# Cross attention and a low-rank expert layer: inputs laid out by the host, the last two score units moved into the step before, the last chunk in halves

### Which function is being tuned?

```
# x, ctx: 128 batches x 64 tokens x 128
# layer 1: x = x + cross_attention(layernorm(x), ctx), 16 heads of 8
q, k, v = relu(ln(x) @ Wq.T), relu(ctx @ Wk.T), relu(ctx @ Wv.T)
A = softmax(8**-0.5 * q k^T) ; x = x + A v
# layer 2: z = layernorm(x); gates of a batch from the mean over its tokens
h = relu(mean(z) @ gw1.T + gb1); gates = softmax(top2(h @ gw2.T + gb2)) over 8 experts
# q, k, v and o are each: rank-16 factors of the two chosen experts beside a full matrix
f(x) = x @ Wm.T + sum_e gate_e * (((x @ V_e.T) * S_e) @ U_e.T) + b
q, k, v = f_q(z) * 8**-0.5, f_k(z), f_v(z)
out = f_o(softmax(q k^T) v)
x = x + out
```

### What was edited?

The host hands over arrays in other layouts: the input with the four pairs of a row side by side (2 KB pieces instead of 512 B), the context already transposed, all weights already transposed in one array, six bias and scale columns in one, and the output is taken in the layout of the input. With that the transposes of weights and context on TensorE and their copies on ScalarE are gone; the weights come in two transfers, the second behind the first three chunks' stores and loads. Score units 6 and 7 of chunk g+2 move from early in step g+1 to the end of step g, behind the transposes of the second couple; the maxima are split, turned, copied and stored at the start of step g+1, ahead of the key ranks and of the gate scaling. The last chunk's transposes, rank products, outputs and store are done in two halves in two PSUM banks, the first half inside the last step. Nothing else of the arithmetic changes; the mean's 1/64 is applied in the gate's activation.

```diff
...
-            load(Chunk(0))
-            for n in range(3):
-                weight(n, d_w3)
-            load(Chunk(1))
+            sp.dma_start(wT[:, 0:3, :], weights[:, 0:3, :]).then_inc(d_w3, 16)
+            load_x(Chunk(0))
+            load_cT(Chunk(0))
+            load_x(Chunk(1))
+            load_cT(Chunk(1))
             load_x(Chunk(2))
-            for n in range(3, NW):
-                weight(n, d_w)
-            load_ctx(Chunk(2))
+            load_cT(Chunk(2))
             load_x(Chunk(3))
-            gate_vectors()
...
-            load_ctx(Chunk(3))
+            load_cT(Chunk(3))
             ones_in(2)
             get_k(Chunk(2))
             get_q(Chunk(2))
-            bias_vectors()
-            rank_vectors()
+            sp.dma_start(wT[:, 3:NW, :], weights[:, 3:NW, :]).then_inc(d_w, 16)
+            vectors()
             load_x(Chunk(5))
             for s in STEPS:
-                if of(s.ahead, 0):
-                    load_ctx(s.ahead)
-                if of(s.ahead, 1):
+                if s.ahead is not None:
                     load_cT(s.ahead)
                 if of(s.far, 0):
                     load_x(s.far)
+                if s.turned is not None and s.g > 0:
+                    shift_in(s.turned)
                 if of(s.prep, 0):
                     put_k(s.prep)
                 if of(s.prep, 1):
                     put_q(s.prep)
-                if s.turned is not None:
+                if s.g == 0:
                     shift_in(s.turned)
                 if of(s.prep, 0):
                     put_q(s.prep)
...
                     store_z(s.done)
                 if of(s.done, 1):
                     store(s.done)
-            store(LAST)
+            for couple in range(2):
+                sp.wait_ge(e_out, couple + 1)
+                pairs = slice(2 * couple, 2 * couple + 2)
+                sp.dma_start(out_rows[LAST.c].rearrange("r (p f) -> r p f", f=D)[:, pairs], osb[LAST.k][:, pairs, :]).then_inc(d_out[LAST.k], 16)
             for k in range(2):
-                sp.wait_ge(d_out[k], 16 * NC // 2)
+                sp.wait_ge(d_out[k], 16 * NC // 2 + (16 if k == LAST.k else 0))
...
-            base(LAST)
+            pool.wait_ge(q_ps, 2 * NC)
+            pool.wait_ge(k_ps, 2 * NC)
+            nc.gpsimd.tensor_tensor(last_xo[:], x1[:, LAST.c * NP:LAST.c * NP + NP, :],
...
-            def ctx_turned(c):
-                act.wait_ge(cT_ps, c.n + 1)
-                nc.scalar.copy(cT[c.r][:].rearrange("f (r j) -> f r j", j=NP),
-                               pa[1][:].rearrange("f (j r) -> f r j", j=NP)).then_inc(cT_ok, 1)
+            def scale_weights(*names):
+                for name in names:
+                    nc.scalar.mul(wT[:, WI[name], :], wT[:, WI[name], :], SCALE).then_inc(w_done, 1)
...
+            def last_turned(couple):
+                act.wait_ge(e_aT, couple + 1)
+                nc.scalar.copy(last_attT[:, half_cols(couple)], last_bank[couple][:, half_cols(couple)]).then_inc(e_aT_ok, 1)
...
-            first_weights()
+            act.wait_ge(d_w3, 16)
+            scale_weights("wq")
             ahead_apply(Chunk(0), range(NP))
             for j in range(3):
                 c = Chunk(j)
-                ctx_turned(c)
+                first_part(c, "k")
                 x_turned(c)
-                if j == 2:
-                    other_weights()
-                first_part(c, "k")
                 first_part(c, "q")
...
             for s in STEPS:
                 a, p, d, t, v = s.att, s.prep, s.done, s.turned, s.val
                 exps(a, 0)
-                if of(p, 0):
-                    ctx_turned(p)
                 exps(a, 1)
                 if of(p, 0):
+                    first_part(p, "k")
                     x_turned(p)
+                if t is not None and s.g > 0:
+                    maxT(t)
                 if s.gate_end is not None:
                     gate_exp(s.gate_end)
                 if of(s.ahead, 0):
                     ahead_apply(s.ahead, range(0, 2))
-                if of(p, 0):
-                    first_part(p, "k")
                 exps(a, 2, 3)
                 if s.gate is not None:
                     gate_hidden(s.gate)
                 if s.g == 8:
-                    act.wait_ge(d_vec, 11 * 16)
-                    nc.scalar.mul(qbs_c[:], qb_c[:], SCALE).then_inc(w_done, 1)
+                    act.wait_ge(d_vec, 6 * 16)
+                    nc.scalar.mul(qbs_c[:], qb_c, SCALE).then_inc(qb_done, 1)
+                    act.wait_ge(d_w, 16)
+                    scale_weights("qW", "qU")
                 if p is not None:
                     first_part(p, "q")
                 if of(p, 1):
                     first_part(p, "k")
                 products(a, 0)
                 exps(a, 4)
-                if t is not None:
+                if s.g == 0:
                     maxT(t)
                 exps(a, 5)
                 if of(s.ahead, 0):
...
                 exps(a, 6, 7)
                 if of(d, 0):
                     z_turned(d)
+                if a.n == LAST.n:
+                    last_turned(0)
                 products(a, 1)
                 if of(v, 0):
                     values(v)
-            att_turned(LAST)
+            last_turned(1)
...
+            def last_rank(couple):
+                dve.wait_ge(e_xv, couple + 1)
+                first = LAST.c * 2 * NP + NP * couple
+                nc.vector.tensor_tensor(last_xv[:, half_cols(couple)].rearrange("e (b t) -> e b t", t=S),
+                                        last_bank[couple][:, half_cols(couple)].rearrange("e (b t) -> e b t", t=S),
+                                        sg["o"][:, first:first + NP].rearrange("e (b o) -> e b o", o=1).broadcast_to([128, NP, S]),
+                                        ALU.mult).then_inc(e_xv_ok, 1)
+            def last_result(couple):
+                dve.wait_ge(e_o, couple + 1)
+                dve.wait_ge(e_xo, 1)
+                dve.wait_ge(d_out[LAST.k], (NC // 2 - 1) * 16)
+                pairs = slice(2 * couple, 2 * couple + 2)
+                nc.vector.tensor_tensor(osb[LAST.k][:, pairs, :].rearrange("t p f -> t (p f)"), last_bank[couple][:, half_cols(couple)],
+                                        last_xo[:, pairs, :].rearrange("t p f -> t (p f)"), ALU.add).then_inc(e_out, 1)
...
                 if s.g == 0:
                     rest(p, "k")
                     rest(p, "q")
-                    for u in range(6):
+                    for u in range(8):
                         maxima(t, u)
+                if t is not None:
+                    max_parts(t)
                 if of(p, 1):
                     gate_rank(p, "q", pa[1])
-                if t is not None:
-                    maxima(t, 6)
-                    maxima(t, 7)
-                if of(p, 1):
                     gate_rank(p, "k", pa[0])
-                if t is not None:
-                    max_parts(t)
                 if s.gate_end is not None:
                     gate_weights(s.gate_end)
                 if p is not None and s.g > 0:
...
                 if m is not None:
                     maxima(m, 4)
                     maxima(m, 5)
-                if of(d, 1):
+                if a.n == LAST.n:
+                    last_rank(0)
+                    divide(a, 1)
                     result(d)
-                divide(a, 1)
-            gate_rank(LAST, "o", pa[1])
-            result(LAST)
+                    last_result(0)
+                elif of(d, 1):
+                    result(d)
+                    divide(a, 1)
+                else:
+                    divide(a, 1)
+                if m is not None:
+                    maxima(m, 6)
+                    maxima(m, 7)
+            last_rank(1)
+            last_result(1)
...
             def cross_keys(c):
-                pe.wait_ge(cT_ok, c.c + 1)
+                pe.wait_ge(d_cT[c.r], c.w * 16 + 16)
+                if after(c.n):
+                    pe.wait_ge(k_r, c.n)
+                if after(c.c - 4):
+                    pe.wait_ge(zT_ok, c.c - 4)
...
+            def last_turn(couple):
+                pe.wait_ge(att_ok, LAST.n * 2 + (couple + 1))
+                if couple == 0:
+                    pe.wait_ge(v_ok, 2 * NC)
+                    pe.wait_ge(mT_ok, 2 * NC)
+                for p in range(2 * couple, 2 * couple + 2):
+                    last = nc.tensor.transpose(last_bank[couple][:, 128 * p:128 * p + 128], att[LAST.k][:, p, :], ident[:])
+                last.then_inc(e_aT, 1)
+            def last_ranks(couple):
+                pe.wait_ge(e_aT_ok, couple + 1)
+                nc.tensor.matmul(last_bank[couple][:, half_cols(couple)], W("oV"), last_attT[:, half_cols(couple)],
+                                 start=True, stop=True).then_inc(e_xv, 1)
+            def last_output(couple):
+                pe.wait_ge(e_xv_ok, couple + 1)
```

(140 more changed lines are left out.)

80 lines of the change are left out of this document (17 added, 63 removed).

### What does the profiler show before the change?

One profiled execution on the slowest core, in us unless ns is written; L12 is line 12 of the kernel. 1 busy time (PEld: TensorE's weight loads), 2 busy tenths in 40 slices (PEclk: granted clock), 3 DMA queues, 4 the chain that ended last, 5 costly groups with the idle time before them and its releaser, 6 DMA issues.

```text
span 650.2 us, 23583 instructions
## 1 busy us (share of the span) xinstructions
PE 602.8 (93%) x9754; PEld 435.3 (67%) x9754; DVE 471.2 (72%) x1253; ACT 327.6 (50%) x655; POOL 209.2 (32%) x323
## 2 busy tenths in 40 slices
PE   5628999999999999999999999999999999999995
PEld 2416777777777776666667667667766776676784
DVE  4835888888888887778777777576757666675753
ACT  4614788778888876645443332342333233323351
POOL 6422455554445533333212211220222022112010
PEclk9957999999999998999999999999999999999999
DMA  7994789989999887575687458546844774476111
GB/s 185 257 268 126 185 232 241 238 230 247 232 234 243 226 223 198 161 181 150 180 208 176 131 109 206 145 117 153 195 144 101 183 173 136 106 190 157 39 38 33
DMA packets 131511, 113.43 MB, mean 174 GB/s; under 512 B 17805, under 2 KB 113997, under 8 KB 128333
## 3 DMA queue, kind: packets, MB, share of 16 engines
q1 hardware_dynamic: 131206, 111.88, 67.6%
q10 hardware_dynamic: 198, 0.05, 0.1%
HBM read 64.05 MB, written 46.14 MB: 169 GB/s over the span
## 4 chain that ended last, share of the span: by engine, by line
PE 80%; DVE 5%; issue 5%; ACT 4%; DMA 3%; SPq 1%; POOL 1%; ACTq 0%; DVEq 0%
PE ps_s L1083 19%; PE ps_av L1117 10%; PE ps_s L1103 8%; PE ps_a L1022 5%; PE ps_a L1023 4%; PE ps_av L1126 3%; PE ps_a L1051 3%; PE ps_a L1066 3%; PE ps_a L1018 3%; PE ps_a L1012 2%; PE ps_a L1045 2%; PE ps_a L1030 2%; PE ps_a L1052 2%; PE ps_a L1067 2%; PE ps_a L987 2%
## 5 line engine op out<-in xcount | busy, mean ns | idle before, releaser
L633 ACT ACTIVATE prob<-ps_s 128x512 f32<-128x512 f32 x256 | 144.2, 598 | 113.7 <-PE ps_s L1103 112.4
L778 DVE TENSOR_REDUCE mx<-ps_s 128x8 f32<-128x512 f32 x256 | 164.9, 687 | 10.6 <-PE ps_s L1083 7.2
L1083 PE MATMUL ps_s<-kbd,qst 96*64 96x128 bf16 x2048 | 143.6, 294 | 12.1 <-ACT mxT L618 7.7
L1083 PEld LDWEIGHTS ps_s<-kbd,qst 96*64 96x64 bf16 x2048 | 104.3, 124 | 54.9 <-issue 37.3
L1103 PEld LDWEIGHTS ps_s<-qst,kbd 102*128 102x128 bf16 x2048 | 85.9, 117 | 44.1 <-issue 39.1
L1103 PE MATMUL ps_s<-qst,kbd 102*128 102x64 bf16 x2048 | 91.9, 199 | 11.2 <-DMA qst<-mxT 10.7
L453 POOL CAST qpart<-q_rest 128x512 bf16<-128x512 f32 x32 | 19.5, 610 | 226.7 <-DVE q_rest L756 226.7
L1117 PEld LDWEIGHTS ps_av<-prob,vbd 128*18 128x18 f32 x4096 | 60.3, 98 | 35.4 <-issue 21.1
L1117 PE MATMUL ps_av<-prob,vbd 128*18 128x64 f32 x4096 | 82.1, 221 | 0.5 <-issue 0.3
L808 DVE TENSOR_TENSOR att<-ps_av,rden 64x128 f32<-64x128 f32 x256 | 73.9, 289 | 4.8
L640 ACT COPY av_sb<-ps_av 128x512 f32<-128x512 f32 x64 | 37.5, 586 | 64.4 <-PE ps_av L1117 64.0
(11 more groups left out here) (125 smaller groups left out, 910.6 us busy)
## 6 DMA issues: line engine op xcount, KB each, us to landing
kbd<-k_parts_dram SPq DMA_DIRECT2D x64, 384.0 KB, 6.8
qst<-q_parts_dram SPq DMA_DIRECT2D x96, 256.0 KB, 5.5
k_parts_dram<-kpart SPq DMA_DIRECT2D x32, 384.0 KB, 2.6
q_parts_dram<-qpart SPq DMA_DIRECT2D x32, 384.0 KB, 3.2
k_parts_dram<-kpart SPq DMA_DIRECT2D x32, 256.0 KB, 2.8
x<-in_x_dram SPq DMA_DIRECT2D x16, 256.0 KB, 6.4
ctx_sb<-in_ctx_dram SPq DMA_DIRECT2D x16, 256.0 KB, 6.4
k_parts_dram<-kpart SPq DMA_DIRECT2D x32, 128.0 KB, 2.7
```

Of the source, the lines that this page charges most:

```text
L633: nc.scalar.activation(prob[n % 4].rearrange("p h t -> p (h t)"), s2[n % 2][:], ACT.Exp).then_inc(exp_ok, 1)
L778: nc.vector.tensor_reduce(mx[:].rearrange("q b (g j p) -> q g j b p", g=4, p=2)[:, g, :, :, couple], s1[unit % 2][:].rearrange("q (j b k) ...
L1083: last = nc.tensor.matmul(s1[unit % 2][S * a:S * a + S, 128 * j:128 * j + 128], qst[c.r][0:ROWS, h, p, :], kbd[c.r][0:ROWS, h, :, p], star ...
```

### What were the times without the change?

| | |
|---|---|
| median of 3 runs | 656.19 us (654.14 to 657.72) |
| profiled execution | 651.91 us, span 650.2 us, granted TensorE clock 0.974 |
| busy share of the span | TensorE 93%, weight load 67%, VectorE 72%, ScalarE 50%, GpSimd 32% |
| TensorE busy between 80 and 620 us | 528.55 of 540 us |
| TensorE granted clock 20 to 40, 40 to 60, 60 to 80, 80 to 145 us | 0.76, 0.64, 0.83, 1.00 |
| DMA share 20 to 40, 80 to 145, 145 to 210, 420 to 500 us | 1.00, 0.90, 0.95, 0.60 |
| first product on TensorE, first score, first shifted score | 5.46, 29.27, 48.47 us |
| step 0's first 16 shifted products, start of the last chunk's transposes | 1.02 us, 641.37 us |
| issue of the last store | 647.42 us |
| turning one chunk of context or input, first layer | 0.60 to 0.66 us each |

### What was predicted before the run?

TensorE was taken to bound the kernel, so a new wait in its queue is time lost. 656 + 26 + 2 - 5 - 3 = 676 us, shaded to 674, range 650 to 683.

### What happened to the run time?

Slower: a run takes 6.6% more time than it did.

The changed kernel takes 699.96 us (median of 4 runs, 697.3 to 702.18) beside 656.73 us of the kernel before: a ratio of 1.0663, 95% interval 1.0626 to 1.0701. The forecast was 674 us, range 650 to 683. The kernel became slower, as forecast, but by 43 us instead of 18.

A forecast was written before the change was run, and what follows sets the result against it.

The forecast's parts named there:

- the sign: Whole kernel: it becomes slower, chance 0.78, against 0.15 for faster and 0.07 for the same.
- The wait in a step: TensorE at the turning of the maxima: waits for VectorE's parts, 1.6 us in the second layer, about 1.0 in the first.
- The steps between the layers: No term of their own; steps that prepare a second-layer chunk were put at net 1.3 us lost each, 16 steps.
- The first layer: First-layer steps: wait of about 1.0 us, less context transposes (0.6) and copied-maxima wait (0.3); 2 us lost in all.
- The last two steps with a turn: Last two steps that turn maxima: about 2.3 us lost in each, as less work stands between.
- The start: Wait of 10.7 us for the first maxima behind queued transfers: 5 us less without weights in front and context copies.
- The end: After the last transposes: halved products overlap the last division, half of 8.8 us goes, put at about 3 us gained.
- The way to the other side: Counter-case: parts ready in time, the 0.3 us wait and transposes pure gain (16 us), 632 us; chance of faster 0.15.

### Why the forecast had the sign and not the size

**The main cause.** The kernel takes 43 us longer (699.96 against 656.73 us) because TensorE, at the start of each step, now waits for VectorE to finish the split maxima: 41.5 us in 31 waits, of which all but 2.6 us stand where other products stood before. The change put the turning of the maxima right behind two score units, the first shifted products and the query ranks, about 2.5 us after the end of the step's last transposes in the second layer; VectorE first divides (0.35 and 1.20 us), then reduces two units (1.29), then splits (0.95), and is done after 4.1 us. Four experiments show it: with only the turning, its copy and its transfer put back behind the shifted units 4 and 5, the kernel takes 658.47 us, and this wait 2.6 us. With TensorE's order as changed and VectorE taking the maxima ahead of the division, the wait is 9.2 us and the time 666.44. With the turning moved a further 1.0 to 1.5 us ahead, the waits are 75.9 us and the time 786.29 (one run). With the eight-unit step undone whole, layouts and halves kept, the time is 654.36, as before the change.

**What the forecast had wrong.** Its sum was 656 us plus 26 and 2 for the new waits, minus 5 at the start and 3 at the end, with a wait priced at its own length. Three terms were mis-sized: the steps between the layers cost 19.9 us instead of some 9, since the moved score unit waits too and the clock falls; the first layer cost 10.6 instead of 2; and the start gave nothing instead of 5.

**The wait in a step: right.** The prediction put the wait at 1.6 us in the second layer and 1.0 in the first. The trace has 1.51 and 1.13. In steps 20 to 28 a step went from 22.2 to 23.6 us, 1.4 more, and the forecast was 1.3. That VectorE would come late was read from the order of the two queues. The Trainium skill, "TensorE: Matmul & The Clock Gate", section on the array's architecture, says that TensorE's queue can pull weight loads ahead of products under way, and that VectorE's takes its work strictly in order. This trace agrees: VectorE takes the maxima of units 6 and 7 at 481.94, behind the division, though both units' scores were done by 481.2; and the key ranks on TensorE, which don't need the maxima, start at 484.41, behind the turning, though TensorE was idle for 1.51 us before it.

**The steps between the layers: the term that was mis-sized most.** The prediction counted steps 12 to 19 like any other, some 9 to 10 us by its own terms; they cost 19.9. The waits for the parts were 9.1 us there, and 1.8 us of waits for the copied maxima went, so the step that it did count came out at about 7.3. Two things were left out. First, score unit 6 was moved next to units 4 and 5 and needs unit 4's maximum, and in three steps (14 to 16) VectorE has both a sum over tokens and the second layer's value copies in front of that: three waits of 1.4 us, 4.2 in all. With the turning put back behind the shifted units 4 and 5 these waits stay, and steps 12 to 19 still cost 171.7 us against 162.0. I had read only whether the parts come in time, not whether the moved scores can start. Second, the granted clock falls, and slower products cost 7.8 us there.

**The clock: left out.** The prediction treated a wait as costing its own length. In the changed kernel the granted clock in steps 12 to 19 is 0.94 against 0.99 before; after a wait of 1.41 us for unit 4's maximum it was 0.50 (1.2 GHz) for nearly 7 us and the query ranks took 2.05 us instead of 1.10. TensorE's busy time in these steps rose from 157.3 to 165.1 us for nearly the same products (the context's transposes of one step went): of the 19.9 us lost there, 7.8 are slower products and 12.1 are idle time. The forecast was even shaded from 676 to 674 us because waiting lets other engines catch up; the runs show nothing of that size, and the clock works the other way. With the turning a product group further ahead, 34 us more of waiting made the kernel 86 us slower, at a clock of 0.874. The Trainium skill, same page, section on the second failure mode of the clock gate, tells that short idle pieces between groups of products, often enough, bring the clock to swing between its two levels. The traces agree, with the reservation that the steady second-layer steps of the changed kernel, each with a wait of 1.5 us, kept a clock of 1.00.

**The first layer: a term of 2 us that was 10.6 in steps 1 to 11.** The transposes of the context are gone (0.47 us of TensorE's time a step, where the prediction counted their duration of 0.6) and so is the 0.3 us wait for the copied maxima. Against that stand the wait for the parts (1.13) and a new one of 0.3 where score unit 2 waits for VectorE. The remaining 0.3 or so is small pieces: the turning itself now stands in front (0.15), and the place that it left gives nothing back, as the transposes of the first couple behind it begin only when ScalarE has copied the products (copy done at 129.10, transposes at 129.16 us). That makes 1.0 us a step in all, beside a forecast of 0.2. All but the wait for the parts is argued from the timelines of one step of each kernel; no run isolates it.

**The last two steps with a turn: 4.6 forecast, 7.1 measured.** The waits there are the longest (2.45 us), and half-speed products follow (shifted units 2 and 3 in 1.06 us instead of 0.68).

**The start: 5 us forecast, none came.** The first shifted product starts at 48.95 us, against 48.47, and the wait in front of it is 11.5 us, against 10.7. The weights that went back in the queue and the context copies were work of the first 20 us, and the DMA engines are full only after that. DMA share and GB/s are the last two numbers here, for the kernel before:

```profile
0.00:20.00 20.00, 10.89 (x37) 5.84 (x38) 11.71 (x29) 10.44 (x21) 11.24 (x31) 1.00 0.76 202
20.00:40.00 20.00, 10.98 (x99) 7.18 (x97) 15.92 (x45) 9.34 (x22) 11.33 (x19) 0.76 1.00 268
40.00:60.00 20.00, 10.87 (x150) 7.35 (x152) 4.00 (x8) 5.68 (x11) 3.86 (x6) 0.64 0.86 210
```

and for the kernel after:

```profile
0.00:20.00 20.00, 9.92 (x24) 4.64 (x24) 11.92 (x31) 8.88 (x17) 11.22 (x32) 1.00 0.49 161
20.00:40.00 20.00, 9.64 (x84) 5.36 (x82) 15.67 (x41) 7.19 (x15) 11.55 (x20) 0.78 1.03 261
40.00:60.00 20.00, 10.38 (x146) 6.93 (x146) 4.00 (x8) 5.20 (x10) 3.59 (x5) 0.62 1.00 254
```

The share fell from 0.76 to 0.49 where there was room, and was 1.03 and 1.00 from 20 to 60 us, where the first maxima wait for their transfer; the first store of key parts was issued at 15.20 us, against 14.99, so the chain into that queue had not become shorter either. No run varied the start alone, so this is argued.

**The end: right.** Some 3 us were forecast and 2.8 came: from the last transposes of products to the end of the span it is 9.0 us, against 11.3, and the step before is 0.6 us shorter. The kernel with the eight-unit step undone and the halves kept has the same 9.0. The size has some luck in it: the prediction also spoke of half of 8.8 us, which would be 4.4.

**The way to the other side: it did not come.** The prediction's strongest counter-case was that the parts would be ready in time, at 632 us. They weren't, and no run came near that time. The layouts and the halves together do have a gain where the order lets it through: with six units in a step, and the context keys behind the score units, the kernel takes 648.92 us, 1.3% under the kernel before (interval 0.6 to 2.0%).

### What carries over to other kernels?

When an operation is moved ahead in the queue of the engine that bounds, time its inputs on the other engine's queue from the same event on, here the step's last transposes: 4.1 us of VectorE against 2.5 us of TensorE. Do it for everything that moved, the score units as well as the turning, and in the steps that carry extra work, not only in the typical one. A wait that comes back each step can cost more than its length once the clock reacts, so hold the forecast's upper bound open where new waits of a microsecond or more appear.

### What did the runs show of the hardware that was not expected?

An idle stretch of TensorE of 1.41 us was followed by the lower clock level for nearly 7 us in one step (granted 0.50, products at 1.9 times their length), and in the kernel with six units and the keys behind them even a stretch of 1.02 us, a wait for a transfer, was followed by it for 3.4 us, while waits of 1.5 us in nine second-layer steps in a row left it at 1.00. With the turning moved ahead of the query ranks, and waits of about 2.45 us in these steps, the clock over them was 0.89. What tells the steps apart is left open; no run varied it.
